# Both gate weights from two exponentials, and gates summed over the ranks, in a fused GNN and mixture-of-experts kernel

## The chip, the cores and the metric

One core of a Trainium2 chip runs the whole program. The metric is device time in microseconds for one execution, median of several runs. Engines: TensorE (PE, matmul; PEld is its weight load), VectorE (DVE), ScalarE (ACT), GpSimd (POOL) and SyncE (SP), which issues nearly all DMAs.

## What is computed

```python
x = x + gnn(layernorm(x), adj)      # h = (1+eps)x + adj@x; relu(h@W1+b1)@W2+b2
x = x + ffn(layernorm(x))
# ffn, for E = 6 experts, TOP_K = 2:
rh = relu(f @ router_w1 + router_b1)
p = softmax(rh @ router_w2 + router_b2)
top_w, top_i = top_k(p, 2)
w = softmax(top_w)                  # two gate weights per token
out_e = relu(relu(f@w1_e+b1_e) @ w2_e + b2_e) @ w3_e + b3_e
ffn = sum over the two ranks j of w[j] * out[top_i[j]]
```

Shapes: x is 8 x 1024 x 128, adj 8 x 1024 x 1024, all float32.

## The kernel before

The work is cut into 16 tiles of 512 tokens (TN), two for each of the 8 graphs. Each tile goes through all stages: the adjacency block is loaded (`raw`), its diagonal gets 1 + eps (GpSimd, L416), VectorE transposes it in eight pieces (`adjT`, L552), ScalarE rounds each piece to a high part (`adj_hi`, L786), GpSimd forms the low part (`adj_lo`, L440), and TensorE aggregates in three passes of high and low parts (L991 to L993). Then follow the two GNN layers (`gin1`, and `gin2` at L1034), the second layernorm, the router, and six experts of three layers each (`expert1`, `expert2`, `expert3` at L1092). All experts are computed for all tokens; the gates, zero for experts that a token did not choose, scale the second hidden layer (`h2e`, L616, which reads the gates in `gate_all`).

Every engine has its own order of steps, written out by hand: a head, and a loop over i in which the engine works at several tiles at once. Semaphores between the engines do the rest. An engine never overtakes its own order.

The gates of tile t come about as follows.
- VectorE: `less_max` (L636, L637) takes the largest logit off. ScalarE: `exp_logits` (L881). VectorE: `top_two` sums (L643), finds the two largest, forms the difference of their probabilities `dm` (L649) and a 0/1 table of the choice, `top` (L654).
- ScalarE: `exp_difference` (L886) takes one exponential, `ed`.
- VectorE: `gate_parts` forms `den` = 1 + ed (L661), the first weight 1/den (L662), the second ed/den (L663), the weighted table (L664, 4 blocks x 2 ranks x 6 experts per partition), the whole gates as a sum of the ranks (L668), their high part by a cast to float32r (L669), a copy of the high part to two places (L671), and the low part as a difference (L672). `gates` thus holds, for each expert, high, low, high and whole: 24 of 32 columns. After one piece of adjacency transpose, `turn_gates` (L679) transposes it to `gatesT`.
- SyncE: `write_gates` (L298, four DMAs) writes all 24 rows to the scratch `gate_rows` in DRAM. `read_gate_parts` (L305) reads the first 18 rows into `gT_stack`, which `expert_biases` (L1101) uses one loop turn later. `read_gates` (L316, three DMAs) spreads the whole gates over all partitions into `gate_all`.

VectorE's loop, around `gate_parts`:

```python
expert_gate(i - 1, 2); gate_parts(i); transpose_adj(i + 3, 1); turn_gates(i)
expert_gate(i - 1, 3); h1_low(i - 1, 5); transpose_adj(i + 3, 2)
```

SyncE's loop, where `reload_adj` loads an adjacency block:

```python
reload_adj(i + 4); write_gates(i); store_y(i - 3); read_gate_parts(i - 1)
load_x_perm(i + 5); read_gates(i, 0); read_gates(i, 1); read_gates(i, 2); load_x(i + 3)
```

In its head SyncE issues `write_gates(0)`, `load_x(3)` and `read_gates(0, 0)`; the loop's first turn then begins with `reload_adj(4)`. On ScalarE `exp_difference(i + 1)` is the last step of a turn and `moments2` (L846) the first of the next. On TensorE `expert3(i - 1, 2)` and `expert3(i - 1, 3)` follow each other, `gin1`'s second half waits for `less_max(i + 1)`, and `expert_biases(i - 1)`, `expert2(i, 1)` and `gin1`'s first half stand ahead of it. On VectorE `less_max(i + 1)` comes directly after `expert_gate(i, 0)`, the first use of tile i's gates.

## Time and profile before

| | |
|---|---|
| median of 3 runs | 466.91 us (465.47 to 467.14) |
| the profiled execution | 467.87 us |
| its span on the core | 466.0 us |
| mean granted clock of TensorE | 0.982 of full speed |
| VectorE, ScalarE, GpSimd busy | 80%, 70%, 66% of the span |
| DMA | 74.74 MB, mean 160 GB/s |

The time of an execution is the span of its core's instructions and about 1.9 us around it. A busy share is an average over the run: what decides is which wait ends last at a place. Times in the rows are microseconds from the span's start unless marked ns. `L616` is line 616 of the kernel before; in the diff the lines move by one or two.

### The profile page before, as it was taken

The page shows a single profiled execution, that of the slowest core. Times are in us where ns is not written, and L with a number is a line of the kernel's source. Part 1 is how long each engine was busy: PE and PEld are TensorE (multiplying, and loading weights), DVE is VectorE, ACT ScalarE, POOL GpSimd, SP SyncE. Part 2 cuts the span into 40 slices and gives each one's busy share as a digit, 9 for nine tenths or more (in the row PEclk, how much of TensorE's full clock was granted, in tenths as well). Part 3 has the DMA queues.
Part 4 walks back from the last instruction along what each step waited for, and adds up shares of the span by engine and source line. Part 5 has one row for each costly group of instructions (what it writes and reads, how often), then busy time and mean ns, then how long its engine had stood idle before and what let it go on. Part 6 is the DMA issues. An engine that isn't in the chain of part 4 may idle for free.

```text
span 466.0 us, 7902 instructions
## 1 busy us (share of the span) xinstructions
PE 430.5 (92%) x2414; PEld 356.9 (77%) x2414; DVE 373.4 (80%) x1049; ACT 327.9 (70%) x755; POOL 307.7 (66%) x267
## 2 busy tenths in 40 slices
PE   3388878899999999999999999999999999999996
PEld 3234657688888878888888788888887888888886
DVE  2357978798899898989799797979889797766753
ACT  1428967597777878698777868787777866666541
POOL 0427975988787886868777787878687875613221
PEclk9689989899999999999999999999999999999999
DMA  8999949958484857759584867869485305051351
GB/s 199 221 221 220 196 99 218 205 198 175 149 193 99 236 114 229 138 190 200 169 184 93 230 116 224 165 187 201 119 221 116 128 4 185 5 162 42 126 191 46
DMA packets 79637, 74.74 MB, mean 160 GB/s; under 512 B 10936, under 2 KB 73164, under 8 KB 79596
## 3 DMA queue, kind: packets, MB, share of 16 engines
q1 hardware_dynamic: 76866, 72.93, 64.7%
q10 hardware_dynamic: 2730, 1.32, 1.3%
q8 instruction: 19, 0.31, 0.3%
q14 instruction: 22, 0.18, 0.1%
HBM read 69.25 MB, written 4.98 MB: 159 GB/s over the span
## 4 chain that ended last, share of the span: by engine, by line
PE 54%; DVE 23%; DMA 9%; issue 6%; SPq 5%; ACT 1%; POOL 1%; ACTq 0%; POOLq 0%
PE bank L991 11%; PE bank L993 10%; PE bank L992 10%; PE bank L1092 10%; PE bank L1034 5%; DMA raw<-adj 5%; DVE h2e L616 4%; PE bank L1004 3%; DMA gate_all<-gate_rows 3%; DVE weight L663 3%; DVE gate_hi L669 3%; DVE adjT L552 2%; PE bank L1057 2%; DVE bn L594 2%; DVE x L587 2%
## 5 line engine op out<-in xcount | busy, mean ns | idle before, releaser
L440 POOL TENSOR_TENSOR adj_lo<-adjT,adj_hi 128x512 fp32r<-128x512 f32 x112 | 149.3, 1336 | 28.1 <-ACT adj_hi L786 28.0
L447 POOL TENSOR_TENSOR h1e_lo<-h1e,h1e_hi 128x512 fp32r<-128x512 f32 x48 | 62.3, 1298 | 67.5 <-ACT h1e L894 67.5
L1092 PE MATMUL bank<-e_sb,h2e 128*128 128x128 f32 x768 | 96.6, 276 | 4.4 <-DVE h2e L616 4.4
L1092 PEld LDWEIGHTS bank<-e_sb,h2e 128*128 128x128 f32 x768 | 93.0, 192 | 9.7 <-DVE h2e L616 6.5
L552 DVE STREAM_TRANSPOSE adjT<-raw 128x512 f32<-128x512 f32 x128 | 86.3, 689 | 13.6 <-POOL raw L416 8.7
L616 DVE SCALAR_TENSOR_TENSOR h2e<-bank,neg_eb,gate_all 128x512 f32<-128x512 f32 x96 | 69.3, 722 | 30.0 <-DMA gate_all<-gate_rows 22.2
L893 ACT ACTIVATE h1e_hi<-bank,bias_cols 128x512 fp32r<-128x512 f32 x96 | 65.5, 683 | 38.1 <-PE bank L993 37.9
L786 ACT ACTIVATE adj_hi<-adjT 128x512 fp32r<-128x512 f32 x112 | 68.2, 625 | 4.3 <-DVE adjT L552 4.3
L894 ACT ACTIVATE h1e<-bank,bias_cols 128x512 f32<-128x512 f32 x96 | 65.2, 679 | 0.0
L606 DVE TENSOR_TENSOR h1e_lo<-h1e,h1e_hi 128x512 fp32r<-128x512 f32 x48 | 44.8, 934 | 7.8 <-ACT h1e L894 7.3
L991 PE MATMUL bank<-adj_hi,xn_lo 128*128 128x512 f32 x112 | 46.9, 419 | 3.9 <-POOL adj_lo L440 3.9
L993 PE MATMUL bank<-adj_hi,xn_hi 128*128 128x512 f32 x112 | 44.6, 398 | 0.0
L992 PE MATMUL bank<-adj_lo,xn_hi 128*128 128x512 f32 x112 | 44.0, 392 | 0.0
L991 PE MATMUL bank<-h1e_hi,e_lo 128*128 128x512 f32 x96 | 40.4, 421 | 2.7 <-DVE c_stack L692 2.3
L991 PE MATMUL bank<-xT_hi,e_lo 128*128 128x512 f32 x96 | 40.5, 422 | 0.4 <-ACT h1e L894 0.4
L992 PE MATMUL bank<-h1e_lo,e_hi 128*128 128x512 f32 x96 | 38.7, 404 | 0.0
L993 PE MATMUL bank<-h1e_hi,e_hi 128*128 128x512 f32 x96 | 38.5, 401 | 0.0
L992 PE MATMUL bank<-xT_lo,e_hi 128*128 128x512 f32 x96 | 38.2, 398 | 0.0
L993 PE MATMUL bank<-xT_hi,e_hi 128*128 128x512 f32 x96 | 38.2, 397 | 0.0
L416 POOL TENSOR_TENSOR raw<-raw,eps_eye 128x256 f32<-128x256 f32 (+1 forms) x34 | 24.2, 715 | 20.3 <-DMA raw<-adj 20.3
L1034 PEld LDWEIGHTS bank<-W_sb,h1T 128*128 128x128 f32 x256 | 30.9, 191 | 2.9 <-issue 1.3
L1034 PE MATMUL bank<-W_sb,h1T 128*128 128x128 f32 x256 | 31.3, 275 | 0.9 <-ACT h1T L837 0.9
(117 smaller groups left out, 812.5 us busy)
## 6 DMA issues: line engine op xcount, KB each, us to landing
raw<-adj SPq DMA_DIRECT2D x60, 512.0 KB, 9.6
gate_all<-gate_rows SPq DMA_DIRECT2D x48, 512.0 KB, 5.5
x<-x SPq DMA_DIRECT2D x16, 256.0 KB, 3.0
y_out<-y SPq DMA_DIRECT2D x16, 256.0 KB, 2.5
x_perm<-x SPq DMA_DIRECT2D x60, 64.0 KB, 2.1
raw<-adj ACTq DMA_DIRECT2D x4, 256.0 KB, 7.4
raw<-adj SPq DMA_DIRECT2D x4, 256.0 KB, 8.5
gate_rows<-gatesT SPq DMA_DIRECT2D x64, 12.0 KB
```

The source lines that it names most:

```text
L440: nc.gpsimd.tensor_tensor(adj_lo[:, n % SLOTS, :], adjT[:, n % RING, :], adj_hi[:, n % SLOTS, :].bitcast(F32), ALU.subtract).then_inc(s_ad ...
L447: nc.gpsimd.tensor_tensor(h1e_lo[:, e % 2, :], h1e[:, e % 2, :], h1e_hi[:, e % 2, :].bitcast(F32), ALU.subtract).then_inc(s_h1lo["pool"], 1)
L552: v_.transpose(adjT[:, n % RING, :].rearrange("p (k i) -> p k i", i=32), src).then_inc(s_tp, 1)
L616: v_.scalar_tensor_tensor(out=h2e[:, e % 2, :], in0=z2[e % 2][:, :], scalar=neg_eb2[:, e:e + 1], in1=gate_all[:, t % 2, e, :], op0=ALU.max ...
L786: nc.scalar.activation(adj_hi[:, n % SLOTS, :], adjT[:, n % RING, :], copy).then_inc(s_adjhi, 1)
L893: nc.scalar.activation(h1e_hi[:, e % 2, :], z1[e % 2][:, :], ACT.Relu, bias=eb1_col[:, e:e + 1])
L894: nc.scalar.activation(h1e[:, e % 2, :], z1[e % 2][:, :], ACT.Relu, bias=eb1_col[:, e:e + 1]) \
L991: mm(dst, w_lo, m_hi, start=start, stop=False)
L992: mm(dst, w_hi, m_lo, start=False, stop=False)
L993: return mm(dst, w_hi, m_hi, start=False, stop=stop)
L1034: last = mm(FC[:, n], h1T[:, c, n], W2_sb[:, c, :], start=(c == 0), stop=(c == NH - 1))
L1092: last = mm(acc[:, n], h2e[:, e % 2, n], e3_sb[:, e, :], start=(e == 0 and k == 0), stop=False, skip_group_check=True)
```

## The change

ScalarE takes two exponentials, of dm and of -dm, into the two columns of `ed`; one addition and one reciprocal over both columns give both weights. The product of L663 goes. The whole gates and the high parts are each a reduction over the rank axis of the weighted table, the second written as float32r, which rounds it. The add, the cast and the doubling copy go. `gates` holds high, low and whole, 18 columns. `write_gates` moves 18 rows; `read_gate_parts` reads the 18 rows of `gT_stack` in two DMAs, rows 0 to 11 (high, low) and rows 0 to 5 again, and its semaphore counts to 32 in place of 16.

```diff
-                    src = gatesT[32 * q:32 * q + 4 * E, t % 2].rearrange("p (k i) -> p k i", i=32)
+                    src = gatesT[32 * q:32 * q + 3 * E, t % 2].rearrange("p (k i) -> p k i", i=32)
...
-                sp.dma_start(gT_stack[0:3 * E, t % 2, :].bitcast(F32), gate_dram[t % 2, 0:3 * E, :]) \
-                    .then_inc(s_gst[t % 2], 16)
+                for to, n in ((0, 2 * E), (2 * E, E)):
+                    sp.dma_start(gT_stack[to:to + n, t % 2, :].bitcast(F32), gate_dram[t % 2, 0:n, :]) \
+                        .then_inc(s_gst[t % 2], 16)
...
-                rows = gate_dram[t % 2:t % 2 + 1, 3 * E + 2 * i:3 * E + 2 * i + 2, :].rearrange("a e n -> a (e n)")
+                rows = gate_dram[t % 2:t % 2 + 1, 2 * E + 2 * i:2 * E + 2 * i + 2, :].rearrange("a e n -> a (e n)")
...
-                steps.then(v_.tensor_scalar(den[:, :], ed[:, :], 1.0, None, ALU.add))
-                steps.then(v_.reciprocal(weight[:, :, 0], den[:, :]))
-                steps.then(TT(weight[:, :, 1], ed[:, :], weight[:, :, 0], ALU.mult))
+                steps.then(v_.tensor_scalar(den[:, :, :], ed[:, :, :], 1.0, None, ALU.add))
+                steps.then(v_.reciprocal(weight[:, :, :], den[:, :, :]))
                 steps.then(TT(weighed[:, :, :, :], top[:, :, :, :],
                               weight[:, :, :].unsqueeze(3).broadcast_to([P, KT, 2, E]), ALU.mult))
-                whole = gates[:, :, 3 * E:4 * E]
-                parts = Steps(dve, s_rs2, t * 2)
-                parts.then(TT(whole, weighed[:, :, 0, :], weighed[:, :, 1, :], ALU.add))
-                parts.then(v_.tensor_copy(gate_hi[:, :, :], whole))
-                twice = gates[:, :, 0:4 * E].rearrange("p k (a b e) -> p k a b e", a=2, b=2)[:, :, :, 0, :]
-                v_.tensor_copy(twice, gate_hi[:, :, :].bitcast(F32).unsqueeze(2).broadcast_to([P, KT, 2, E]))
-                TT(gates[:, :, E:2 * E], whole, gate_hi[:, :, :].bitcast(F32), ALU.subtract).then_inc(s_gates, 1)
+                both = weighed[:, :, :, :].rearrange("p k j e -> p k e j")
+                whole, high = gates[:, :, 2 * E:3 * E], gates[:, :, 0:E]
+                parts = Steps(dve, s_rs2, t)
+                v_.reduce_sum(whole, both, AX)
+                with nc.allow_low_precision(reason="the high part of a split"):
+                    high_done = v_.reduce_sum(high.bitcast(F32R), both, AX)
+                parts.then(high_done)
+                TT(gates[:, :, E:2 * E], whole, high, ALU.subtract).then_inc(s_gates, 1)
...
-                nc.scalar.activation(ed[:, :], dm[:, :], ACT.Exp).then_inc(s_ex, 1)
+                nc.scalar.activation(ed[:, :, 0], dm[:, :], ACT.Exp)
+                nc.scalar.activation(ed[:, :, 1], dm[:, :], ACT.Exp, scale=-1.0).then_inc(s_ex, 1)
...
-                pe.wait_ge(s_gst[t % 2], 16 * (t // 2 + 1))
+                pe.wait_ge(s_gst[t % 2], 32 * (t // 2 + 1))
```

VectorE's instructions in a turn of its loop, from expert_gate(i - 1, 2) to turn_gates(i), before (sizes are those of the output; `bank` is a PSUM bank):

```order
L616 SCALAR_TENSOR_TENSOR h2e<-bank,neg_eb,gate_all 128x512
L661 TENSOR_SCALAR den<-ed 128x4
L662 RECIPROCAL weight<-den 128x4
L663 TENSOR_TENSOR weight<-ed,weight 128x4
L664 TENSOR_TENSOR weighed<-top,weight 128x48
L668 TENSOR_TENSOR gates<-weighed 128x4x6
L669 CAST gate_hi<-gates 128x24
L671 COPY gates<-gate_hi 128x4x2x6
L672 TENSOR_TENSOR gates<-gates,gate_hi 128x4x6
L552 STREAM_TRANSPOSE adjT<-raw 128x512
L679 STREAM_TRANSPOSE gatesT<-gates 128x128
```

The same place with the change:

```order
L617 SCALAR_TENSOR_TENSOR h2e<-bank,neg_eb,gate_all 128x512
L662 TENSOR_SCALAR den<-ed 128x8
L663 RECIPROCAL weight<-den 128x8
L664 TENSOR_TENSOR weighed<-top,weight 128x48
L670 TENSOR_REDUCE gates<-weighed 128x4x6
L672 TENSOR_REDUCE gates<-weighed 128x4x6
L674 TENSOR_TENSOR gates<-gates 128x4x6
L553 STREAM_TRANSPOSE adjT<-raw 128x512
L681 STREAM_TRANSPOSE gatesT<-gates 128x128
```

Eight instructions between the two large ones have become six; what stands around them is as it was. SyncE's issues in a turn of its loop, from write_gates to the first read_gates, with the change:

```order
L297 DMA gate_rows<-gatesT 72x1x32 [waits gates_turned]
L297 DMA gate_rows<-gatesT 72x1x32 x3
L286 DMA y_out<-y 128x4x128 [waits y_ready]
L306 DMA gT_stack<-gate_rows 12x512 [waits experts_summed,gate_rows_out]
L306 DMA gT_stack<-gate_rows 6x512
L250 DMA x_perm<-x 32x4x128 [waits xn_ready]
L250 DMA x_perm<-x 32x4x128 x3
L317 DMA gate_all<-gate_rows 128x1024 [waits expert_h2_ready,gate_rows_out]
```

Before, the writes are 96x1x32, and one issue of 18x512 (L305) stands where there are now two.

## Rows read from the trace of the kernel before

**Rows 1.** The page, busy time, share of the span and instructions of each engine.

```profile
PE 430.5 (92%) x2414; PEld 356.9 (77%) x2414; DVE 373.4 (80%) x1049; ACT 327.9 (70%) x755; POOL 307.7 (66%) x267
```

**Rows 2.** The chain that ended last: start, us, what; the start and gin2.

```profile
66.35 15.63 DMA raw<-adj
...
86.00 0.50 PE bank L991
...
106.77 1.80 PE bank L1034 x16
...
132.89 1.80 PE bank L1034 x16
...
237.77 1.80 PE bank L1034 x16
...
264.79 1.80 PE bank L1034 x16
...
395.77 1.78 PE bank L1034 x16
```

**Rows 3.** Waits of the whole run: total us, times, longest.

```profile
ACT ve L846 <- DVE mv L599: 17.6, 15, 2.4
...
PEld bank L1092 <- DVE h2e L616: 6.5, 11, 0.6
```

**Rows 4.** Timeline of PE: start, us, instruction, [idle before and releaser].

```profile
142.56 1.05 PE L1092 MATMUL bank<-e_sb,h2e 128*128 128x128 f32 x8
144.02 1.16 PE L1092 MATMUL bank<-e_sb,h2e 128*128 128x128 f32 x8 [0.40 <-DVE h2e L616]
...
155.36 0.40 PE L991 MATMUL bank<-hT_hi,W_lo 128*128 128x512 f32 x1
...
452.57 0.50 PE L991 MATMUL bank<-h1e_hi,e_lo 128*128 128x512 f32 x1 [0.41 <-DVE h2e L616]
```

**Rows 5.** Timeline of DVE in one tile: gate_parts, then expert_gate(i, 0) and less_max.

```profile
138.28 1.16 DVE L663 TENSOR_TENSOR weight<-ed,weight 128x4 f32<-128x4 f32 x1
...
139.94 1.22 DVE L669 CAST gate_hi<-gates 128x24 fp32r<-128x24 f32 x1
141.19 1.24 DVE L671 COPY gates<-gate_hi 128x48 f32<-128x48 f32 x1
...
142.44 0.70 DVE L552 STREAM_TRANSPOSE adjT<-raw 128x512 f32<-128x512 f32 x1
...
153.80 0.75 DVE L616 SCALAR_TENSOR_TENSOR h2e<-bank,neg_eb,gate_all 128x512 f32<-128x512 f32 x1 [1.43 <-DMA gate_all<-gate_rows]
...
154.68 0.18 DVE L637 TENSOR_TENSOR lgd<-bank,mx 128x24 f32<-128x24 f32 x1
```

**Rows 6.** Instructions of single lines: duration ns min/median/max, first and last start.

```profile
L643 DVE TENSOR_REDUCE sm<-pr x16: 160/164/167, 51.3 to 436.7; 128x4 f32<-128x24 f32 x16
...
L663 DVE TENSOR_TENSOR weight<-ed,weight x16: 165/1164/1165, 56.0 to 441.1; 128x4 f32<-128x4 f32 x16
L664 DVE TENSOR_TENSOR weighed<-top,weight x16: 207/208/1245, 57.0 to 441.3; 128x48 f32<-128x48 f32 x16
```

**Rows 7.** Timeline of POOL beside gate_parts.

```profile
138.13 1.30 POOL L440 TENSOR_TENSOR adj_lo<-adjT,adj_hi 128x512 fp32r<-128x512 f32 x1
139.82 1.30 POOL L440 TENSOR_TENSOR adj_lo<-adjT,adj_hi 128x512 fp32r<-128x512 f32 x1 [0.40 <-ACT adj_hi L786]
141.08 1.30 POOL L455 TENSOR_TENSOR x<-x,b_row 128x512 f32<-128x512 f32 x1
```

**Rows 8.** Timeline of SP's DMA issues, the same tile.

```profile
143.36 3.24 SPq L298 DMA_DIRECT2D gate_rows<-gatesT  x4
...
147.28 0.36 SPq L305 DMA_DIRECT2D gT_stack<-gate_rows  x1
...
149.59 1.33 SPq L316 DMA_DIRECT2D gate_all<-gate_rows  x3
```

**Rows 9.** One stretch: us, busy PE, PEld, DVE, ACT, POOL, granted clock, DMA.

```profile
87.30:90.80 3.50, 3.50 (x10) 2.75 (x9) 3.33 (x11) 1.28 (x6) 3.50 (x4) 0.51 1.11 234
```

More of the change, by code:

```diff
@@ L98, in build @@
         lgd = sb("lgd", [P, KT, E])
-        mx, sm, inv, dm, ed, den = (sb(n, [P, KT]) for n in ("mx", "sm", "inv", "dm", "ed", "den"))
+        mx, sm, inv, dm = (sb(n, [P, KT]) for n in ("mx", "sm", "inv", "dm"))
+        ed, den, weight = (sb(n, [P, KT, 2]) for n in ("ed", "den", "weight"))
         pr, best = sb("pr", [P, KT, 8]), sb("best", [P, KT, 8])
@@ L102, in build @@
         top, weighed = sb("top", [P, KT, 2, E]), sb("weighed", [P, KT, 2, E])
-        weight = sb("weight", [P, KT, 2])
-        gate_hi = sb("gate_hi", [P, KT, E], F32R)
         gates = sb("gates", [P, KT, 32])
@@ L114, in build @@
         xn_first = y[:, :, :, :].rearrange("p a k d -> p (a k) d")
-        gate_dram = nc.dram_tensor("gate_rows", [2, 4 * E, TN], F32).ap()
+        gate_dram = nc.dram_tensor("gate_rows", [2, 3 * E, TN], F32).ap()
         e1_raw, e2_raw = (gate_all[:, 1, i:i + 2, :].rearrange("p e n -> p (e n)")[:, 0:E * P]
@@ L521, in _ @@
             TT = nc.vector.tensor_tensor
-            ROUTE_STEPS = 10
+            ROUTE_STEPS = 9
             v_.memset(rw1_raw, 0.0).then_inc(s_clear, 1)
```

## The prediction

> **What bounds the kernel now.** First the page's busy shares: TensorE is busy for 92% of the span, no other engine for more than 80% [rows 1]. So time is won only where TensorE stands still, or where its start or its end moves. Next the chain that ended last. Its gin2 pieces (L1034) come once per tile, and from the one at 106.77 to the one at 395.77 lie 11 tiles in 289.00 us [rows 2]. An undisturbed tile takes 26.12 us (106.77 to 132.89), the longest 27.02 (237.77 to 264.79). Third, the waits: TensorE's weight loads of expert3 (L1092) wait for h2e of L616 eleven times, 6.5 us in all and at most 0.6 each [rows 3]. TensorE's own timeline shows the place: in expert3(i-1, 2) and (i-1, 3) eight rows start at 142.56 and the next eight at 144.02 [rows 4]. Sixteen unhindered rows of that size take 1.78 (the last row of rows 2), so eight take 0.89, and the second eight could have started at 143.45. **Each tile loses 0.57 us there.**
>
> Why is h2e(i-1, 3) late? On VectorE it stands behind gate_parts(i), a transpose and turn_gates(i). In gate_parts three tiny instructions take over a microsecond: the product L663 1.16, the cast L669 1.22, the copy L671 1.24 [rows 5]. In its fastest execution L663 needs 0.165 [rows 6]. GpSimd's timeline explains the rest: L663 (138.28) starts while adj_lo (138.13 to 139.43) runs and ends at 139.44; L669 (139.94) starts inside the next adj_lo (139.82 to 141.12) and ends at 141.16; L671 does the same against the b2 addition (141.08 to 142.38) [rows 5, 7]. These three are stalled by GpSimd, each until that instruction's end.
>
> **VectorE, per tile.** den and the reciprocal grow from 4 to 8 elements; by the small sizes of the rows that is nothing (L664 with 48 elements takes 0.208, L663 with 4 takes 0.165: 1 ns an element [rows 6]). L663 goes, and L664 takes its place at 138.28. It too reads two SBUF tiles, and GpSimd is already running: it takes its stalled duration, 1.245 [rows 6], to 139.52. Two reductions follow. The nearest row, L643 (24 elements in), took 160 to 167 ns in 16 executions; 24 more elements give 0.19 each, between L643's 0.16 and L664's 0.21. The second needs no wait on the first. With 0.03 between dependent instructions the subtraction is ready at about 139.87, and GpSimd's adj_lo started at 139.82 [rows 7]. So I take it as stalled, ending where the cast ends now, 141.16. The transpose that now starts at 142.44 [rows 5] starts at about 141.09: **1.35 us earlier.** The gap of 0.05 could fall the other way: then the subtraction ends at 140.04 and VectorE gains 2.4. From below: if a reduction were stalled as well, the subtraction would meet the b2 addition, end near 142.4, and 0.1 would be gained.
>
> The stalls are a rule of the Trainium skill too (SBUF — State Buffer, section "Who interferes with whom"): a VectorE instruction with two SBUF inputs contends with a GpSimd instruction that reads SBUF, whoever issues first keeps the port pair for the whole instruction, and on trn2 `tensor_reduce` never contends. The trace agrees where it can: L663 ends 0.01 after adj_lo. The rule speaks against crediting the change with three stalls of a microsecond: two instructions with two SBUF inputs remain, and by it VectorE gains 1.35. Were each removed instruction simply worth its duration, the gain would be 1.16 + 1.22 + 1.24 less about 0.2 for the reductions, 3.4, and the start below could gain up to 2 more.
>
> **TensorE, per tile.** 1.35 is more than 0.57, so the wait for h2e(i-1, 3) goes wholly, with 0.78 to spare; even a third of the gain would remove most of it. A tile then takes 26.12 - 0.57 = 25.55, and 11 take 281.05: 7.95 less than 289.00. This holds if nothing else is late next.
>
> **What is late next: the gate rows.** SyncE writes them (L298, four issues in 3.24, 0.81 each), then issues gT_stack (L305, 0.36), x_perm and the reads of gate_all (L316, from 149.59) [rows 8]. When the first lands, VectorE, which has waited 1.43 for it, runs h2e(i, 0) at 153.80 and less_max, whose last instruction L637 ends at 154.86 [rows 5]. TensorE's second gin1 needs that and starts at 155.36 [rows 4]: 0.50 of slack. The change brings gatesT 1.35 earlier; the doubled read of gT_stack costs SyncE one more issue, ahead of x_perm and the gate reads: 0.40 with its gap (bounds: 0.36, L305's own, and 0.81, L298's). The reads land 0.95 earlier while TensorE comes 0.57 earlier, so the slack becomes 0.88. The tile from 237.77 was 0.90 longer than an undisturbed one; if that was gate rows landing 0.90 + 0.50 = 1.40 later than usual, 0.52 of it survives. I charge one such tile: 7.95 - 0.5 = **7.4**. The write shrinks from 24 to 18 rows per block; its issue is between unchanged and three quarters (0.2 less for each of four). The trace holds no second size, so I take it unchanged and keep 0.8 for the low end.
>
> **The second exponential** is one more instruction of four elements on ScalarE per tile. It stands ahead of moments2, which waits for VectorE's statistics (L846: 15 waits, 17.6 in all, 1.2 on average [rows 3]). Anything under that is covered: nothing. Without cover it would push ScalarE's order back by its own length, not TensorE's. **The second gT_stack copy** is issued 0.40 behind L305's 147.28 and 0.36; the far larger read of gate_all issued at 149.59 lands by 153.80 [rows 5, 8], 4.2 later, so this one is there by about 152.3. By the program's order the biases' four small matmuls and six others stand ahead of the gin1 of 155.36 [rows 4], so they start near 153.3. With gatesT 1.35 and TensorE 0.57 earlier the margin grows. Nothing; without it TensorE would wait in every tile, which is rival A's price over again.
>
> **The start.** In the chain the adjacency load that starts at 66.35 and takes 15.63 releases GpSimd and, through it, TensorE at 86.00 [rows 2]. That load, reload_adj(4), stands on SyncE behind read_gates(0, 0), which waits for tile 0's gate rows. Sooner gate rows bring it forward: by 1.35 if it goes as in a later tile, by 0.4 if nothing is stalled there (then only L663's 0.165, a copy as small, and their gaps go). I take **1.1**, since GpSimd's work is dense there too.
> At 87.30 to 90.80 the granted clock is 0.51 (1.2 GHz), soon after the wait that ended at 86.00; at 2.4 GHz that work would take about half as long [rows 9]. TensorE will still wait there. I leave it, and put plus and minus 1.7 into the range.
>
> **The tail.** TensorE waits 0.41 at 452.57 for the last tile's gates [rows 4]. The extra issue of 0.40 stands ahead of that read, and what VectorE gains there is between the 0.4 of an unstalled chain and 1.35: between nothing and the whole 0.4, taken as **0.2**.
>
> **Sum.** 7.4 + 1.1 + 0.2 = 8.7. The profiled execution took 467.87 (span 466.00 and 1.87 around it), 0.96 over the median of 466.91. It would become 459.2; against the median, **458.2**.
>
> **Rivals.**
> A. *The gate rows take the place of the wait removed.* For it: VectorE already waits for them, 1.43 in the tile shown, and they come through a queue with one more issue. Against: most tiles have 0.50 of slack, which grows. If every tile's rows landed as late as in the 27.02 tile, 0.52 of each tile stays: 5.7 of 7.95 is lost, the gain is 2.2 + 1.1 + 0.2 = 3.5, and the time 463.4.
> B. *The reductions are stalled like the cast they replace.* VectorE gains 0.1, TensorE's wait shrinks to 0.47, the gate rows land 0.3 later, inside the slack: 1.1 gained, 0.3 lost in the late tile: 466.1, no change. L643's narrow 160 to 167 ns speaks against it.
> C. *Slower: SyncE's queue.* The gates come no earlier, and the added issue costs 0.81 as the gate writes' do. It decides from 0.50 on, where the slack ends: 0.31 in each of 11 tiles and 0.8 at the tail, 4.2 in all: 471.1. It needs VectorE's gain to fail as in B, and the dear price with it.
> That the change does not do what it says is only B: the instruction order shows the product, cast and copy gone.
>
> **How the numbers follow.** Forecast 0.75, A 0.14, B 0.07, C 0.04. The forecast's own range: up to 1.7 (clock), 0.9 (start), 0.5 (late tile) and 0.2 (tail) more, to 454.9; the clock the other way gives 459.9. Reaching to A gives 454.9 to 463.4, with B and C left out. A measurement of this kernel can tell about 0.5% (2.3 us) from no change: the forecast and A are faster, B is the same, C slower.
>
> **What would show each step.** Right: L1092's wait for L616 gone from TensorE's list, with L1034 starts 25.5 to 25.7 apart; L664 at about 1.2 in most tiles, the subtraction too, the reductions near 0.19 always; VectorE's wait for gate_all longer than 1.43, as VectorE comes earlier to it; the first long adjacency load about 1 us sooner. Wrong: reductions near 1.2 (B), TensorE waiting for less_max in most tiles (A), SyncE issues of gT_stack near 0.8 (towards C), or another wait of TensorE that takes its place in every tile.

## The result and the profile after

| | before | after |
|---|---|---|
| median of 4 runs each, side by side (us) | 467.02 (465.47 to 469.50) | 453.58 (452.42 to 455.09) |
| ratio after / before | | 0.971, 95% interval 0.966 to 0.976 |
| profiled execution (us) | 467.87 | 453.85 |
| its span (us) | 466.00 | 452.1 |
| predicted, against 466.91 | | 458.2 (454.9 to 463.4) |

The change makes the kernel faster, by 13.4 us where 8.7 were forecast. The time lies 1.3 us below the range. The busy shares of the profile after, as in [rows 1]:

```profile
PE 424.0 (94%) x2414; PEld 355.2 (79%) x2414; DVE 353.0 (78%) x1017; ACT 328.7 (73%) x771; POOL 302.9 (67%) x267
```

VectorE lost 32 instructions and ScalarE has 16 more, one exponential per tile. The chain that ended last, to be laid beside [rows 2]: tile 4's adjacency load, then gin2 (now L1039) once a tile.

```profile
64.88 13.83 DMA raw<-adj
...
103.13 1.80 PE bank L1039 x16
...
128.90 1.78 PE bank L1039 x16
...
154.14 1.78 PE bank L1039 x16
...
179.37 1.78 PE bank L1039 x16
...
229.85 1.80 PE bank L1039 x16
...
255.54 1.78 PE bank L1039 x16
...
381.70 1.78 PE bank L1039 x16
```

The reader can split the 13.9 us of the two spans here. **The start:** 103.13 for 106.77, 3.64 us. **Eleven tiles:** 381.70 - 103.13 = 278.57 for 289.00, 10.43 us. **The tail:** 452.1 - 381.70 = 70.40 for 70.23, 0.17 lost. An undisturbed tile takes 25.23 us (154.14 to 179.37) for 26.12; two are longer, 25.77 (103.13 to 128.90) and 25.69 (229.85 to 255.54), together 1.0.

The waits of TensorE's matmuls between 107 and 400 us hold one line; h2e, for which they had waited in eleven tiles, is gone from them:

```profile
PE bank L996 <- DVE lgd L638: 0.4, 2, 0.2
```

VectorE in one tile after, at the place of [rows 5]:

```profile
159.55 1.18 DVE L664 TENSOR_TENSOR weighed<-top,weight 128x48 f32<-128x48 f32 x1
160.76 0.20 DVE L670 TENSOR_REDUCE gates<-weighed 128x24 f32<-128x48 f32 x1
160.88 0.19 DVE L672 TENSOR_REDUCE gates<-weighed 128x24 fp32r<-128x48 f32 x1
161.11 1.30 DVE L674 TENSOR_TENSOR gates<-gates 128x24 f32<-128x24 f32 x1
162.34 0.70 DVE L553 STREAM_TRANSPOSE adjT<-raw 128x512 f32<-128x512 f32 x1
...
163.79 0.67 DVE L607 TENSOR_TENSOR h1e_lo<-h1e,h1e_hi 128x512 fp32r<-128x512 f32 x1
...
166.88 0.67 DVE L581 TENSOR_TENSOR xT_lo<-bank,xT_hi 128x512 fp32r<-128x512 f32 x1
...
174.16 0.75 DVE L617 SCALAR_TENSOR_TENSOR h2e<-bank,neg_eb,gate_all 128x512 f32<-128x512 f32 x1 [1.69 <-DMA gate_all<-gate_rows]
```

And GpSimd beside it, as in [rows 7]:

```profile
159.37 1.29 POOL L441 TENSOR_TENSOR adj_lo<-adjT,adj_hi 128x512 fp32r<-128x512 f32 x1
161.08 1.29 POOL L441 TENSOR_TENSOR adj_lo<-adjT,adj_hi 128x512 fp32r<-128x512 f32 x1 [0.41 <-ACT adj_hi L788]
162.33 1.30 POOL L456 TENSOR_TENSOR x<-x,b_row 128x512 f32<-128x512 f32 x1
```

L664 starts 0.18 after adj_lo and ends at 160.73, 0.07 after it; the subtraction L674 starts 0.03 after the next adj_lo and ends at 162.41, 0.04 after it. Two stalls are left of three, and the transpose that follows takes 0.70 beside the b2 addition as it did without it. From gin2 it lies 162.34 - 154.14 = 8.20 us away, where in the kernel before it lay 142.44 - 132.89 = 9.55 [rows 2, 5]: 1.35 earlier, the value predicted. The reductions over all 16 tiles (min/median/max in ns):

```profile
L670 DVE TENSOR_REDUCE gates<-weighed x16: 203/203/206, 56.9 to 427.3; 128x24 f32<-128x48 f32 x16
```

```profile
L672 DVE TENSOR_REDUCE gates<-weighed x16: 194/194/197, 57.0 to 427.4; 128x24 fp32r<-128x48 f32 x16
```

By the Trainium skill (SBUF — State Buffer, section "Who interferes with whom") a reduction never contends with GpSimd on this chip. The trace agrees where it can be told: tile 0's two started at 56.91 and 57.03, inside an adj_lo (56.76 to 58.04), and took 0.21 and 0.20. In the eleven steady tiles both reductions fell into a gap in which GpSimd did nothing (160.66 to 161.08 here), so their 0.2 there, where the cast and the copy had taken 1.22 and 1.24 us [rows 5], tells nothing of stalls; a run below tests it.

Where TensorE's time came from is read from its timeline, tile against tile. Before, behind the wait of [rows 4]:

```profile
145.01 0.60 PE L1041 MATMUL bank<-ident,xn 128*128 128x128 f32 x4
...
148.01 0.40 PE L993 MATMUL bank<-h1e_hi,e_hi 128*128 128x512 f32 x1
148.30 0.51 PE L991 MATMUL bank<-xT_hi,rw_lo 128*128 128x512 f32 x1
148.64 0.39 PE L992 MATMUL bank<-xT_lo,rw_hi 128*128 128x512 f32 x1
```

After, the same places:

```profile
163.80 1.95 PE L1097 MATMUL bank<-e_sb,h2e 128*128 128x128 f32 x16
165.58 0.60 PE L1046 MATMUL bank<-ident,xn 128*128 128x128 f32 x4
...
168.58 0.39 PE L998 MATMUL bank<-h1e_hi,e_hi 128*128 128x512 f32 x1
168.81 0.39 PE L996 MATMUL bank<-xT_hi,rw_lo 128*128 128x512 f32 x1
169.04 0.39 PE L997 MATMUL bank<-xT_lo,rw_hi 128*128 128x512 f32 x1
```

From the start of expert3(i-1, 2) to the transposed xn, both expert3 together, it took 145.01 - 142.56 = 2.45 us before and takes 1.78 now: 0.67 won, not 0.57. The other 0.10 is the restart: the first matmuls behind a wait follow each other more slowly. The second place is router1, whose first matmul waits for xT_lo. Before, it started 0.29 behind its predecessor and its own successor 0.34 behind it; after, both distances are 0.23. That is 0.17 more: 0.06 of waiting, 0.11 of restart. 0.67 + 0.17 = 0.84 of the 0.89 per tile; 0.05 are spread over the rest. VectorE's timeline of the kernel before shows why xT_lo was late there, in the tile of [rows 5]:

```profile
143.89 1.31 DVE L606 TENSOR_TENSOR h1e_lo<-h1e,h1e_hi 128x512 fp32r<-128x512 f32 x1
...
147.60 0.64 DVE L580 TENSOR_TENSOR xT_lo<-bank,xT_hi 128x512 fp32r<-128x512 f32 x1
```

From gin2 it started 147.60 - 132.89 = 14.71 us away, after 166.88 - 154.14 = 12.74. Of the 1.97, 1.35 come from gate_parts and 0.64 from h1e_lo. It took 1.31, since it started beside GpSimd's own h1e_lo (143.39 to 144.65); now it takes 0.67 and is done before that one starts (164.65). A stall outside gate_parts has gone as well.

### The profile page after: what moved, and what is told of

Read it like the earlier page. It is cut to its first block, busy times and chain, and to the rows that moved or that the text cites. A ratio compares the mean times of both kernels' runs of the same rounds, so it can differ in the third digit from the quotient of the medians.

```text
span 452.1 us, 7902 instructions
## 1 busy us (share of the span) xinstructions
PE 424.0 (94%) x2414; PEld 355.2 (79%) x2414; DVE 353.0 (78%) x1017; ACT 328.7 (73%) x771; POOL 302.9 (67%) x267
## 4 chain that ended last, share of the span: by engine, by line
PE 71%; DMA 8%; DVE 7%; SPq 7%; issue 2%; POOL 2%; ACT 2%; ACTq 0%; POOLq 0%
PE bank L996 15%; PE bank L1097 14%; PE bank L997 14%; PE bank L998 14%; PE bank L1039 6%; DMA raw<-adj 5%; PE bank L1009 4%; DMA gate_all<-gate_rows 3%; SPq L297 3%; PE bank L1062 2%; SPq L250 2%; PE bank L1106 2%; PE bank L1046 1%; DVE h2e L617 1%; DVE weighed L664 1%
## 5 line engine op out<-in xcount | busy, mean ns | idle before, releaser
L441 POOL TENSOR_TENSOR adj_lo<-adjT,adj_hi 128x512 fp32r<-128x512 f32 x112 | 144.6, 1295 | 23.7 <-ACT adj_hi L788 23.7
L1097 PE MATMUL bank<-e_sb,h2e 128*128 128x128 f32 x768 | 93.7, 275 | 0.0
L607 DVE TENSOR_TENSOR h1e_lo<-h1e,h1e_hi 128x512 fp32r<-128x512 f32 x48 | 39.5, 823 | 6.9 <-ACT h1e L899 6.5
L417 POOL TENSOR_TENSOR raw<-raw,eps_eye 128x256 f32<-128x256 f32 (+1 forms) x34 | 24.2, 715 | 17.9 <-DMA raw<-adj 17.9
L1039 PEld LDWEIGHTS bank<-W_sb,h1T 128*128 128x128 f32 x256 | 30.9, 192 | 2.8 <-issue 1.3
L1039 PE MATMUL bank<-W_sb,h1T 128*128 128x128 f32 x256 | 31.3, 276 | 0.9 <-ACT h1T L839 0.9
```

Source lines behind the costliest of these rows:

```text
L441: nc.gpsimd.tensor_tensor(adj_lo[:, n % SLOTS, :], adjT[:, n % RING, :], adj_hi[:, n % SLOTS, :].bitcast(F32), ALU.subtract).then_inc(s_ad ...
L1039: last = mm(FC[:, n], h1T[:, c, n], W2_sb[:, c, :], start=(c == 0), stop=(c == NH - 1))
L1097: last = mm(acc[:, n], h2e[:, e % 2, n], e3_sb[:, e, :], start=(e == 0 and k == 0), stop=False, skip_group_check=True)
```

## The experiments

The theory to be tested: in each tile VectorE comes earlier by the one stall of three that the change takes away, TensorE loses both its waits for VectorE, and its own work is the floor that remains; the start follows the gates of tile 0 through SyncE's queue. The rivals: the weights' half of the change does it; fewer instructions, whatever their stalls, do it; the start's gain has another cause. Times below are medians, ratios against the kernel before run beside each.

**The weights alone.** The kernel before with two exponentials and one reciprocal:

```diff
...
-steps.then(v_.reciprocal(weight[:, :, 0], den[:, :]))
-steps.then(TT(weight[:, :, 1], ed[:, :], weight[:, :, 0], ALU.mult))
...
+steps.then(v_.reciprocal(weight[:, :, :], den[:, :, :]))
...
+nc.scalar.activation(ed[:, :, 1], dm[:, :], ACT.Exp, scale=-1.0)
...
```

> The kernel before with the weights of the change alone: two exponentials, one addition and one reciprocal, no product; the add, the cast, the doubling copy and the single gT_stack read stay. Theory S (gate_parts meets two GpSimd instructions in place of three, and TensorE loses its two waits per tile): L664 is stalled in the product's place; the add follows, the cast slips in just before GpSimd's next adj_lo, the copy is stalled by it. One stall of three is gone, VectorE gains about 1.2 us a tile, the TensorE waits at expert3(i-1, 3) and at router1 go, tiles 25.2 to 25.4 apart, 454 to 457 in all: nearly the whole gain from half the change. If the cast comes 0.1 us later it is stalled too and the copy meets the b2 addition: then nothing is gained, 466 to 467. Rival L (the time comes back in proportion to the instructions and rows taken out): a third to a half of 13.4, 460 to 463.

Measured: 466.25 us, ratio 0.997 (0.995 to 0.999). Eleven tiles take 288.1 us, the undisturbed one 26.12. The product's stall is gone, and VectorE runs into the next ones:

```profile
163.41 1.18 DVE L664 TENSOR_TENSOR weighed<-top,weight 128x48 f32<-128x48 f32 x1
164.63 0.18 DVE L668 TENSOR_TENSOR gates<-weighed 128x24 f32<-128x24 f32 x1
164.85 0.18 DVE L669 CAST gate_hi<-gates 128x24 fp32r<-128x24 f32 x1
165.06 1.21 DVE L671 COPY gates<-gate_hi 128x48 f32<-128x48 f32 x1
166.19 1.34 DVE L672 TENSOR_TENSOR gates<-gates,gate_hi 128x24 f32<-128x24 f32 x1
```

Three stalls of 1.2 to 1.3 us as before, two at other instructions. I had expected 454 to 457: the cast did slip in ahead of GpSimd's next adj_lo (164.93), but I had overlooked that the subtraction, behind the stalled copy, meets the b2 addition (166.19). Removing a stalled instruction removes no stall as long as the next one takes it over. Beside the changed kernel, the add and the cast stand here where the two reductions stand there, and run as fast; what is there in addition is the copy. A kernel with the add and the cast but without the copy was not run, so that the gain comes from the missing copy is read from the two timelines and not shown by a run.

**The sums alone.** The changed kernel with the weights as before, that is with the lines above undone.

> The change with the weights of before: one exponential, the product L663 back; both reductions, the 18 written rows and the two gT_stack reads stay. Theory S: the product is stalled where L664 is in the change, L664 runs in 0.21, the reductions run in 0.2 each, and the subtraction is stalled by the same adj_lo as in the change: two stalls again, tiles 25.2 to 25.4 apart, 453 to 455.5. With the run of the weights alone the two halves then each give nearly all of the gain, and do not add up. Rival L: half to two thirds of 13.4, 458 to 460.5.

Measured: 455.1 us, ratio 0.975 (0.972 to 0.978); tiles of 25.23, eleven in 279.0. The sums, with the 18 rows and the doubled read that come with them, carry the steady gain.

**A stall put back.** The changed kernel with one more sum of two SBUF tiles behind the subtraction:

```diff
 TT(gates[:, :, E:2 * E], whole, high, ALU.subtract).then_inc(s_gates, 1)
+dve.wait_ge(s_gates, t + 1)
+TT(spare[:, :, :], weighed[:, :, 0, :], weighed[:, :, 1, :], ALU.add)
```

> The change with one more VectorE instruction behind the subtraction of gate_parts: a 128x24 addition of two SBUF tiles into a tile that nothing reads. Theory S: it starts inside GpSimd's b2 addition and is stalled for about 1.2 us, which puts the third stall back. TensorE's waits at expert3(i-1, 3), 0.6 to 0.7 with the restart, and at router1 come back in most tiles: tiles 25.9 to 26.1 apart, 460 to 464 in all. Rival L: one short instruction more, 0.2 us of VectorE a tile, which has room: 453.5 to 454.5.

**The same work, unstalled.** A third reduction in its place, `v_.reduce_sum(spare[:, :, :], both, AX)`:

> The change with one more VectorE instruction at the same place as in the run with the stall put back, but a reduction of one SBUF tile, 128x48 to 128x24, into a tile that nothing reads. Theory S: a reduction is not stalled; 0.2 us, within VectorE's room: 453 to 455, tiles 25.2 apart. If it is the mere count of instructions in the chain that TensorE waits for: as much lost as in the run with the stall put back, 458 or more.

Measured: with the stall 464.14 us, ratio 0.993 (0.991 to 0.996), tiles of 26.12, eleven in 288.3; without it 454.91, ratio 0.975 (0.971 to 0.978), tiles of 25.29, eleven in 278.9. The two differ in one instruction a tile, of the same output size. First the sum, then the reduction, over 16 tiles:

```profile
L677 DVE TENSOR_TENSOR spare<-weighed x16: 182/1224/1226, 58.4 to 438.2; 128x24 f32<-128x24 f32 x16
```

```profile
L677 DVE TENSOR_REDUCE spare<-weighed x16: 203/204/204, 58.4 to 428.4; 128x24 f32<-128x48 f32 x16
```

Here the reduction stands beside a busy GpSimd, in twelve tiles inside the b2 addition that stalls the sum. In this one the b2 addition ran from 162.28 to 163.59:

```profile
162.40 0.20 DVE L677 TENSOR_REDUCE spare<-weighed 128x24 f32<-128x48 f32 x1
```

One stall of 1.2 us decides the steady gain; the count of instructions does not.

**No arithmetic changed at all.** The kernel before, with GpSimd's b2 addition moved past two adj_lo, so that VectorE's copy and subtraction don't meet it:

```diff
-                add_b2(i + 2)
                 h1_low(i, 0)
 ...
                 adj_low(i + 3, 2)
+                add_b2(i + 2)
```

> The kernel before with one step moved in GpSimd's loop: add_b2(i + 2) from behind adj_low(i + 3, 0) to behind adj_low(i + 3, 2), where GpSimd stands idle. No gate instruction is touched. Theory S: the copy L671 no longer meets the b2 addition and runs in 0.2; VectorE gains about 1 us a tile, TensorE's wait at expert3(i-1, 3) goes and that at router1 mostly: tiles 25.2 to 25.6 apart, 456 to 460; the start stays as before. If the gain of the change comes from its shorter instructions or its rows: no change, 466 to 468.

Measured: 458.86 us, ratio 0.980 (0.977 to 0.983), tiles of 25.27 to 25.30 undisturbed. VectorE's copy took 0.19 where it had taken 1.24 [rows 5]:

```profile
163.63 1.22 DVE L669 CAST gate_hi<-gates 128x24 fp32r<-128x24 f32 x1
164.88 0.19 DVE L671 COPY gates<-gate_hi 128x48 f32<-128x48 f32 x1
```

One step moved on GpSimd gives most of the steady gain of the whole change: 8.5 us in eleven tiles, where the change has 10.4. The start, at 106.02, stays late.

**Both.** The changed kernel with the same move:

> Leaves nothing of the computation out; after with the second bias' addition moved on GpSimd behind adj_low(i+3, 2), the edit that alone made the kernel before 8.9 us faster (458.86 us). Theory S (both edits take the same VectorE stalls off the same waits of TensorE, which has 0.42 us of waits left in the loop of after): the gains do not add, tiles stay at 25.2 us and the time is 453 to 455 us. Theory I (the edits act on separate costs): the gains add, 444 to 447 us. A middle value would say that TensorE still has a stall that the records do not show as a wait.

Measured: 455.61 us, ratio 0.969 (0.965 to 0.974), undisturbed tiles of 25.23. The gains do not add, as the theory wants. Two things would give that, and this run does not part them: TensorE had nothing left to win in the steady tiles, and the b2 addition stalls no instruction of the changed kernel's gate_parts, so that its move frees none.

**xT_lo late again.** The changed kernel with ten small transposes on VectorE right ahead of x_lo(i+1), behind all that expert3 waits for:

```diff
+for j in range(10):
+    v_.transpose(spare[:, j, :], ident[:, :])
 x_lo(i + 1)
```

> Leaves nothing of the computation out; it adds, in every tile, ten transposes of the identity (128x128) on VectorE right ahead of the subtraction that makes xT_lo (x_lo), behind all that expert3(i-1,3) waits for. Estimated from 0.20 us from start to start: xT_lo comes about 2.0 us later. In after xT_lo ended 1.24 us earlier, against the router's first matmul, than the kernel before had it, where the router waited 0.06 us. Theory R (the router's wait for xT_lo is the second place at which TensorE waited in the kernel before): the wait comes back, longer, 0.5 to 0.9 us per tile with the restart; the tiles are 25.7 to 26.2 us, the loop's 11 tiles 283 to 288, and the time 458 to 464 us. Theory H (only h2e for expert3 counted): the tiles stay at 25.2 to 25.3 us and the time at 453 to 455 us.

Measured: tiles of 26.05 to 26.10, eleven in 286.9, as the first theory said. The wait is at router1, and only there:

```profile
175.64 0.51 PE L999 MATMUL bank<-xT_hi,rw_lo 128*128 128x512 f32 x1 [0.55 <-DVE xT_lo L582]
```

So xT_lo can bound the tile by itself. The time, 467.56 us (ratio 0.997, 0.994 to 1.000), is over 3 us above the range that I had given: the transposes also stand in the start (gin2 at 108.06, 4.9 later than in the changed kernel) and in the tail (2.4 longer), and I had counted the eleven tiles alone.

**The start: c_stack.** The kernel before with copy_bias_terms() ahead of gate_parts(0), since TensorE waits 2.3 us for it there:

> The kernel before with one step moved in VectorE's head: copy_bias_terms (c_stack) ahead of gate_parts(0), so that TensorE's expert2(0, 0) does not wait for it behind the gates. Theory D (the start is set by the adjacency load of tile 4, and so by when tile 0's gate rows are written): TensorE's wait near 58 shrinks by about 2 us and its clock does not fall at 60 to 63, but it only waits longer at 86 for adj_lo; the gates of tile 0 come some 0.3 later. 466 to 468, no change. Rival C (the clock and TensorE's own wait in the head carry the 3.6 us that the start gained): 463 to 465.

Measured: 467.73 us, ratio 1.001 (0.998 to 1.004): nothing. TensorE waited 3.99 us for h1e_lo at 62.38 instead, which was late by the same VectorE order.

**The start: the adjacency first.** The kernel before with reload_adj(4) ahead of read_gates(0, 0):

> The kernel before with one step moved in SyncE's head: reload_adj(4) ahead of read_gates(0, 0). Theory D: the load is issued when tile 2 is transposed, about 1 us sooner, and no longer shares the engines with the 0.5 MB of the first gate read ahead of it: it lands 1 to 3.4 us sooner, the first gin2 of the loop (106.77 in before) comes as much sooner, and the end too: 463.5 to 466. Rival C: no change, 466.5 to 467.5.

Measured: 470.22 us, ratio 1.006 (1.003 to 1.008), slower, and my expectation missed. The adjacency landed at 79.10, 2.9 sooner, but the gate rows, now behind 2 MB of it, were read at 67.66 and landed at 80.07, and TensorE waited for the logits behind them:

```profile
81.20 0.50 PE L992 MATMUL bank<-hT_hi,W_lo 128*128 128x512 f32 x1 [2.78 <-DVE lgd L638]
```

Here the order on SyncE trades one late transfer for another. (In this execution the gate write itself started 1.71 later than in the profile of before, at 61.58, so the size of the loss is not the order's alone.)

**The start: gates late again.** The changed kernel with eight small transposes between gate_parts(0) and turn_gates(0), for tile 0 only:

```diff
 gate_parts(0)
+for j in range(8):
+    v_.transpose(spare[:, j, :], ident[:, :])
 turn_gates(0)
```

> Leaves nothing of the computation out; it adds, once, for tile 0, eight transposes of the identity (128x128, a scratch buffer) on VectorE between gate_parts(0) and turn_gates(0). A 128x128 transposition took 0.26 to 0.31 us in the trace of after and let the next start 0.20 to 0.24 us behind its start, so tile 0's gates are to come 1.6 to 2.0 us later than in after, at about 59.7 to 60.1 us of the span, where the kernel before had them (59.53). Theory L: after's start came from tile 0's gates alone, since SyncE issues the loads of tile 4's adjacency behind the gate write. Then those loads land at 81 to 82.5 us instead of 78.8, the first gin2 of the loop starts at 105.5 to 107 us instead of 103.1, the tiles stay at 25.2 us, and the time is 456 to 458 us. Theory N: the start's 3.6 us are of another origin (the runs differ in their heads anyhow). Then gin2 stays at 103.1 to 103.8 us and the time at 453 to 455 us.

Measured: 455.8 us, ratio 0.972 (0.968 to 0.977). The gate write starts 1.90 later (60.35 for 58.45), GpSimd gets the adjacency 2.37 later (81.15 for 78.78), gin2 comes 2.33 later:

```profile
66.75 14.33 DMA raw<-adj
81.15 0.73 POOL raw L418
...
105.46 1.78 PE bank L1042 x16
```

In this pair the start follows the gates of tile 0, us for us and a little more. The profiled execution rose by 0.7 and not by 2.3, since no tile was late here (eleven in 277.67) and the tail was 0.7 shorter.

**The doubled read alone.** The kernel before, gT_stack read in two DMAs of 12 and 6 rows:

> The kernel before with the read of gT_stack cut in two DMAs (12 and 6 rows) and the semaphore counted to 32, as in the change, and nothing else. Measures what the change's added issue costs: 0.35 to 0.8 us of SyncE per tile ahead of x_perm and the gate reads. Gate rows land that much later; the slack of 0.50 before less_max covers it in most tiles, the late tiles lose it: 467 to 469.5. If SyncE's queue were no bound at all: 467.

Measured: 469.0 us, ratio 1.004 (1.001 to 1.007): the extra issue costs 1.2 us. The pair takes 0.74 us on SyncE where one issue took 0.36 [rows 8].

**The gate reads first.** The changed kernel, with SyncE's three gate reads ahead of the x_perm load, against the two late tiles. There the logits came late because the x_perm issues ahead of the reads had been slow, 2.66 us for 1.75 else:

```profile
243.63 2.66 SPq L250 DMA_DIRECT2D x_perm<-x  x4
246.40 1.32 SPq L317 DMA_DIRECT2D gate_all<-gate_rows  x3
```

> Leaves nothing of the computation out; in SyncE's loop the three reads of gate rows are issued ahead of the load of x_perm. In after two tiles of the eleven were late by 0.5 us each: in both the four x_perm issues took 2.66 and 3.30 us where they took 1.75 else, the gate rows' broadcast came behind them, then the biased h2e, then the logits' subtraction, for which TensorE waited 0.17 and 0.25 us. Theory Q (the issue order makes the two late tiles): all tiles are 25.2 us, the loop 277.5 to 277.8 us instead of 278.57, and the time 452 to 453.5 us, under after's by a part that is near what can be measured. Rival X (x_perm, now some 1.4 us later, makes the statistics of LayerNorm late, for which VectorE waited 0.8 us already, and the logits with them): the tiles are 25.3 us or more and the time is 454 us or more.

Measured: 492.11 us, ratio 1.051 (1.047 to 1.055). The rival's mechanism, at a price that neither side had: 38 us over the changed kernel.

```profile
181.53 1.81 SPq L317 DMA_DIRECT2D gate_all<-gate_rows  x3
183.39 1.93 SPq L250 DMA_DIRECT2D x_perm<-x  x4
```

```profile
189.70 0.87 DVE L560 BATCH_NORM_STATS2 bn<-x_perm 128x6 f32<-128x128 f32 x4 [5.78 <-DMA x_perm<-x]
```

The issue comes only 1.8 us later, but x_perm, 64 KB a piece, now lands 5.2 us after its issue (median) instead of 2.1: three reads of 512 KB are ahead of it. VectorE waits for it 66.4 us in 12 waits, and the logits and TensorE behind VectorE. The Trainium skill (DMA: Bandwidth & Descriptors, section "Two DMAs through the same engine are not ordered") says that transfers of one queue start in their order on each DMA engine; the two medians agree.

**x_perm first.** The other order: the x_perm load right behind the adjacency, ahead of the gate write, while SyncE has nothing to do:

```diff
 reload_adj(i + 4)
+load_x_perm(i + 5)
 write_gates(i)
 ...
-load_x_perm(i + 5)
 read_gates(i, 0)
```

> Leaves nothing of the computation out; in SyncE's loop the load of x_perm is issued right behind the loads of the adjacency, ahead of the gate write, where SyncE stood idle for 9.6 us of a tile in the trace of after (153.69 to 163.25). The gate rows' reads then come 1.75 to 3.3 us earlier, and x_perm, with the adjacency ahead of it in the queue, is there before it is needed if it lands within 15 us. Theory Q2 (the two late tiles of after come from x_perm's issues ahead of the gate reads; the run with the reads first only moved the lateness to x_perm): no late tile is left, 11 tiles take 277.6 to 277.8 us instead of 278.57, VectorE's wait for gate_all shrinks from 1.7 us to nothing in most tiles, and the time is 452 to 453.5 us, 0.5 to 1.5 under the run of after beside it, which is near the limit of what can be told. Rival X2 (x_perm behind 2 MB of adjacency lands too late for the LayerNorm statistics): TensorE waits for lgd, and the time is over 455 us.

> The changed kernel itself, once more, beside the run with x_perm early. If the start's 3.6 us belong to the change, tile 4's adjacency lands at 78.8 to 79.4 us again and the first gin2 of the loop starts at 103.1 to 103.8; if 2 us of them were this one profile's luck, they come at 81 and 105.5. The tiles are 25.23 us either way, with one to three late ones, and the time is 453 to 455.5 us.

Measured side by side: 453.39 us, ratio 0.968 (0.965 to 0.971), and 454.28 for the changed kernel, 0.969 (0.967 to 0.972). All eleven tiles of the first take 25.23, 277.56 in all, and between 100 and 384 us its TensorE waits for nothing; the changed kernel has three late tiles this time (25.68, 25.54, 26.07), 279.18 in all. VectorE's eleven waits for gate_all between 107 and 385 us shrink from 19.6 to 10.7 us in all, so the reads do come sooner. That the late tiles come from x_perm's place in the queue fits this, but is not shown: the run with the gates late again had no late tile either, with x_perm in its old place. The times agree in sign but their intervals overlap, and the 0.9 us are not told apart from no change. What the repeated run was made for came out: the adjacency landed at 79.20 and gin2 at 103.50, as expected for a start that belongs to the change.

## Why the prediction was right, and where it was wrong

**VectorE, per tile: right.** 1.35 predicted, 1.35 measured. The stall moved to L664 (1.18), the subtraction was stalled into the place of the cast, the reductions took 0.19 and 0.20. Rival B did not come, but the steady tiles did not try it: the reductions ran while GpSimd stood idle. The first and the fourth run show the two halves: a removed instruction hands its stall on, and a reduction beside a GpSimd instruction doesn't take one.

**TensorE, per tile: the step that failed.** "Each tile loses 0.57 us there" made 25.55 the floor; it is 25.23, and the wait that I priced is not the last one of the tile. I priced the wait for h2e by its gap and forgot that the engine restarts slowly behind a wait (0.10), and I missed router1's wait for xT_lo (0.06, and 0.11 of restart). It stood in the list of waits of the kernel before, as the weight loads':

```profile
PEld bank L991 <- DVE xT_lo L580: 5.1, 12, 1.5
```

After, that wait is there once. "This holds if nothing else is late next" was checked for what becomes late, not for what else was late already. For xT_lo, VectorE gained 1.97 rather than 1.35. The later wait decides: with the weights alone, and with the stall put back, VectorE came 0.1 earlier and the wait for h2e shrank from 0.40 to 0.30, but h1e_lo behind it took 1.41 for 1.31, xT_lo started 14.71 behind gin2 as before, router1 waited 0.1 longer, and the tile stayed at 26.12. So 0.1 of VectorE's time was worth nothing to the tile, and 1.35 was enough because with it h1e_lo left its own stall. With xT_lo alone late, the tile was 26.05 to 26.10 without any wait for h2e. The 0.32 a tile are 3.5 us in eleven; less the 0.5 of late tiles below, they are the 3.0 by which the steady gain was missed.

**Gate rows: right in kind, half in size.** Their slack was 0.50 and should have become 0.88; it stayed, since the rows came 0.89 earlier against gin2 (20.91 to 20.02) and TensorE 0.89 too. VectorE's wait for them grew from 1.43 to 1.69 as predicted. One late tile was charged with 0.5; there were two, with 1.0, three in the second profile of the changed kernel, and none in the runs with the gates late again and with x_perm first. In both late tiles of the first, x_perm's issues ahead of the reads were slow (3.30 and 2.66); why they are slow in some tiles is open. Rival A did not come: TensorE waits for the logits twice, not in every tile. Eleven tiles: 10.43 won for 7.4 predicted.

**SyncE: right.** The pair of gT_stack reads takes 0.73, so the second costs 0.37 (0.40 taken); alone it costs 1.2 us of time; that VectorE's gain hides it here is argued, as no run has the change without it. The smaller gate write issues no faster: 774 ns each for 769. Rival C's 0.81 didn't come.

**The second exponential and the biases: right.** 0.20 us on ScalarE, whose wait for the LayerNorm statistics is 16.6 us for 17.6 [rows 3]; the biases' matmuls wait for no engine and no DMA, and the idle time ahead of their weight loads is 4.2 us in all for 4.4.

**The start: the other step that failed, by size.** 1.1 taken, at most 1.35 by its working, and 0.9 more in the range; it was 3.64. The gate write came 1.42 earlier (58.45 for 59.87, SyncE's first issue of it), slightly above my end. But GpSimd got the adjacency 3.27 earlier: the transfer in the chain took 13.83 for 15.63. And from there to gin2 it took 24.35 for 24.72. The granted clock stayed at 1.00 (2.4 GHz) throughout that stretch, where it had been at 0.51 (1.2 GHz) from 87.30 to 90.80 [rows 9]:

```profile
58.00:94.00 36.00, 31.91 (x161) 24.61 (x162) 30.07 (x84) 25.23 (x59) 29.46 (x27) 1.00 0.84 179
```

So the fall of the clock that I had left out with plus and minus 1.7 was worth about 0.4 at gin2, an estimate from these two distances. It need not be the change's: with the weights alone, the doubled read alone and b2 moved, the granted clock was 1.00 from 82 to 100 us too. The start in thirteen profiles (us of the span; the first GpSimd instruction on the adjacency marks its landing):

| kernel | gate write starts | adjacency landed | gin2 |
|---|---|---|---|
| before | 59.87 | 82.05 | 106.77 |
| weights alone | 59.78 | 81.39 | 105.73 |
| doubled read alone | 61.08 | 82.90 | 107.24 |
| b2 moved | 61.72 | 81.79 | 106.02 |
| c_stack early | 61.19 | 81.13 | 105.49 |
| changed, gates late | 60.35 | 81.15 | 105.46 |
| sums alone | 58.98 | 79.01 | 103.34 |
| changed, stall back | 58.86 | 79.42 | 103.80 |
| changed, reduction in its place | 58.81 | 79.03 | 103.39 |
| changed | 58.45 | 78.78 | 103.13 |
| changed, again | 58.62 | 79.20 | 103.50 |
| changed, x_perm first | 58.58 | 78.87 | 103.21 |
| both | 59.41 | 80.80 | 105.77 |

gin2 follows the landing by 24.2 to 24.7 in every row but the last, where TensorE waited 0.7 for the logits too. The landing follows the gate write by 20.0 to 20.6 in the rows with early gates (58.45 to 58.98), and by 19.9 to 22.2 in the others. So all six kernels with early gates have gin2 at 103.1 to 103.8, and all others at 105.4 or later: a gain at the start belongs to the change, and 2.3 us of it are what a delay of 1.9 takes away again. Its size is not known as well as the 3.64 look: single profiles of the two groups lie 1.7 to 4.1 apart. Nor do the gates alone set the landing: among the late ones the latest write (61.72) has not the latest landing, and in the run with xT_lo late again the write started at 59.17 and the adjacency landed at 81.75. Why the load takes some 2 us longer in some executions is open: no run changed what else was on the DMA queues at that time.

**The tail: wrong in sign, small.** 0.2 gained was predicted, 0.17 was lost; TensorE waits 0.5 for the last gates, where it waited 0.41 [rows 4].

VectorE's part of the mechanism, and the chance of 0.89 for faster, stood. The range was too narrow since two terms of the sum, 0.57 and 1.1, were each taken from one place and one path.

## What to carry to other kernels

To price a wait that a change removes, lay the two neighbours of the wait against an unhindered pair elsewhere in the trace and count the restart too; then go through the rest of the period for the next wait on the same supplier, however small, because the one and the other are paid from the same lateness, and the last one decides. Removing a stalled instruction gave almost nothing here while the stall had a successor to move to; one instruction fewer for it to move to, or the rival engine's work in another place, gave the gain (10.0 us in eleven tiles with the sums alone, 8.5 with the b2 addition moved). On a queue that issues in order, look at what stands ahead of a small load with a deadline: issued in the queue's idle time it was waited for no more in the steady tiles, and behind three large reads 1.8 us of issue order cost 38 us.

## What the runs showed of the hardware

- TensorE's restart behind a wait: 0.10 to 0.11 us more than the wait itself (at router1, 0.34 for 0.23 us between the starts of the first two 128x512 matmuls).
- Which VectorE instruction is stalled beside GpSimd changes with a shift of 0.2 us: the cast that started 0.12 after an adj_lo took 1.22, and the one that started 0.08 ahead of it (weights alone) took 0.18. Stalled instructions with 128x4, 128x24 and 128x48 outputs all ended within 0.07 us of GpSimd's end.
- A reduction was not stalled: 0.20 us inside the b2 addition in twelve tiles, where a sum of two SBUF tiles took 1.22.
- GpSimd's 128x4 power (L435, 1.02 us) stalled none that started inside it: in the changed kernel L664 took 0.21 at 386.52 and at 409.60, inside L435 (385.95 to 386.97, 409.02 to 410.04).
- A DMA of 64 KB took 2.1 us to land (median) with nothing large ahead of it in its queue, 5.2 behind 1.5 MB and 8.8 behind 2 MB.
- Four gate-write issues took 3.26 us on SyncE with 18 rows a block, and 3.24 with 24.
